# A vision transformer layer in split fp32r: token pieces, constants, Q's squares and the tail rearranged

**Trace summary.** The page is one execution under the profiler, slowest core; times in us unless marked ns, Lnnn a source line. Parts: engine busy times, 40 slices in busy tenths (PEclk is TensorE's granted clock), DMA queues, the critical chain, the costliest instruction groups (busy, mean ns, idle before and its releaser), DMA issues.

```text
span 158.2 us, 3327 instructions
## 1 busy us (share of the span) xinstructions
PE 145.9 (92%) x1193; PEld 130.7 (83%) x1194; DVE 111.6 (71%) x257; ACT 96.9 (61%) x223; POOL 84.4 (53%) x93
## 2 busy tenths in 40 slices
PE   6999898899999899998999999979999999999950
PEld 2779797799976679797978998969999999999940
DVE  0076879947587888979785546758768777688664
ACT  3084897497579796766789987215457445444511
POOL 6400089263447776999688385754534444434212
PEclk9999999999999999999999999999999999999995
DMA  5999999700033000303300000000000000000102
GB/s 171 290 369 242 247 278 228 202 0 4 2 99 99 2 4 0 99 4 102 104 0 0 4 2 0 6 0 0 0 0 4 0 0 0 4 2 0 39 17 56
DMA packets 4399, 10.60 MB, mean 67 GB/s; under 512 B 608, under 2 KB 1312, under 8 KB 4384
## 3 DMA queue, kind: packets, MB, share of 16 engines
q1 hardware_dynamic: 4384, 10.41, 23.5%
HBM read 9.96 MB, written 0.44 MB: 66 GB/s over the span
## 4 chain that ended last, share of the span: by engine, by line
PE 47%; DVE 16%; POOL 13%; issue 6%; ACT 6%; DMA 6%; SPq 3%; POOLq 0%; DVEq 0%; ACTq 0%
DMA stage<-w_qkv_b 6%; PE ps L1172 5%; PE ps L1173 4%; PE ps L1176 4%; PE ps L1174 4%; PE ps L1175 4%; POOL reg_w L350 3%; DVE reg_p L804 3%; PE ps L1328 2%; DVE reg_q L790 2%; POOL reg_p L380 2%; PE ps L1308 2%; SPq L296 2%; PE ps L1461 2%; PE ps L1424 2%
## 5 line engine op out<-in xcount | busy, mean ns | idle before, releaser
L350 POOL TENSOR_TENSOR reg_w<-stage,reg_w 128x768 fp32r<-128x768 f32 x12 | 22.8, 1917 | 22.7 <-ACT reg_w L469 14.3
L408 POOL TENSOR_TENSOR reg_r<-reg_q,reg_r 128x288 fp32r<-128x288 f32 x22 | 17.9, 816 | 22.2 <-ACT reg_r L642 22.2
L642 ACT ACTIVATE reg_r<-reg_q 128x288 fp32r<-128x288 f32 x24 | 10.6, 443 | 25.8 <-DVE reg_q L979 25.8
L958 DVE TENSOR_SCALAR reg_q<-ps,bup 128x288 f32<-128x288 f32 x24 | 12.4, 516 | 5.7 <-PE ps L1176 5.5
L979 DVE SCALAR_TENSOR_TENSOR reg_q<-reg_q 128x288 f32<-128x288 f32 x24 | 13.9, 580 | 2.8 <-ACT reg_q L634 0.6
L1172 PE MATMUL ps<-reg_r,reg_w 128*128 128x288 f32 x48 | 14.9, 311 | 0.0
L469 ACT ACTIVATE reg_w<-stage 128x768 fp32r<-128x768 f32 x14 | 11.8, 845 | 4.4 <-DMA stage<-w_qkv_a 1.4
L1173 PE MATMUL ps<-reg_r,reg_w 128*128 128x288 f32 x48 | 14.2, 295 | 0.0
L1176 PE MATMUL ps<-reg_r,reg_w 128*128 128x288 f32 x48 | 14.1, 295 | 0.0
L1174 PE MATMUL ps<-reg_r,reg_w 128*128 128x288 f32 x48 | 14.1, 294 | 0.0
L1175 PE MATMUL ps<-reg_r,reg_w 128*128 128x288 f32 x48 | 14.1, 294 | 0.0
(11 more groups left out here) (210 smaller groups left out, 468.6 us busy)
## 6 DMA issues: line engine op xcount, KB each, us to landing
reg_x<-xw_in SPq DMA_DIRECT2D x6, 416.0 KB, 6.2
stage<-w_gu_a SPq DMA_DIRECT2D x4, 384.0 KB, 4.9
stage<-w_gu_b SPq DMA_DIRECT2D x8, 192.0 KB, 3.7
stage<-w_qkv_a SPq DMA_DIRECT2D x3, 384.0 KB, 9.6
stage<-w_qkv_b SPq DMA_DIRECT2D x6, 192.0 KB, 9.6
stage<-w_down SPq DMA_DIRECT2D x3, 384.0 KB, 3.1
wout<-w_out SPq DMA_DIRECT2D x1, 576.0 KB, 13.2
out<-reg_q SPq DMA_DIRECT2D x6, 72.0 KB, 1.6
```

The source lines that it names most:

```text
L350: nc.gpsimd.tensor_tensor(dst[:, 1, :], raw, f(dst[:, 0, :]), ALU.subtract).then_inc(s_wlop, 1)
L408: nc.gpsimd.tensor_tensor(acts[:, n % NACT, 1], act_f[:, n % 4], f(acts[:, n % NACT, 0]), ALU.subtract).then_inc(s_alo, 1)
L958: nc.vector.tensor_scalar(upw[:, n % 4], ps[:, e_bank(n) + 1, 0:TH], bup1[:, c:c + 1], LIMIT + 1, ALU.add, ALU.min).then_inc(s_u, 1)
```

**Starting point.**

| what | value |
|---|---|
| time, median of 3 runs | 159.34 us (159.23 to 160.83) |
| the profiled execution, its own time | 160.0 us |
| its span, first to last instruction | 158.2 us |
| granted TensorE clock, mean | 0.988 |
| TensorE matmul busy | 145.9 us (92%), 1193 instructions |
| VectorE busy | 111.6 us (71%), 257 |
| ScalarE busy | 96.9 us (61%), 223 |
| GpSimd busy | 84.4 us (53%), 93 |
| DMA, 10.60 MB | mean 67 GB/s, nearly all before 33 us |

**Computes.**

```
x (16,96,96,3) -> patches of 16 -> 576 tokens x 768
h  = patches @ tok_W + tok_b                            # 576 x 192
q, k, v = split(h @ w_qkv.T) into 12 heads of 64        # norms of q and k are over the 12 heads
q = q * rsqrt(norm(q, axis=heads) + 1e-8);  k likewise
h  = layernorm(h + softmax(q k^T / scale[head]) v @ w_out.T + b_out)
logits = h @ Wr + br;  top 2 of 8 experts, softmax of the two
gu = min(h @ Wgu[e] + bgu[e], 7);  gate, up = gu[:192], max(gu[192:], -7)
act = (up + 1) * gate * sigmoid(1.702 gate)
out = layernorm(h + sum over the 2 experts of w_e * (act @ Wd[e] + bd[e]))
```

**Patch.**

- The token piece now holds its weights first. Piece 0 comes in two DMAs, the weights with the first half of the tokens, then the second half. Three pieces instead of two are multiplied natively. The fillers ahead go from 8 to 6, and the ones before the first Q units from 2 to 1.
- Of Q's second weight piece, 256 columns are split first, for the first two units; the rest follows the token evacuation.
- The identity, mask and row constants, and the low part of the router and bias weights, move from VectorE to GpSimd.
- For Q, VectorE scales and copies first; ScalarE then squares in place, in the PSUM banks, and VectorE adds the squares from there. The bank is free when the sum has been made.
- The router's five matmuls a tile become three (high and low parts side by side in 16 columns, added by VectorE); the bias product of the last 64 features takes one matmul instead of two.
- In the expert stage and the tail some steps are put in another order: one low part moves from VectorE to GpSimd, two scalings of the first half come before the last high part, and the last statistics interleave.

```
@@ -39,11 +39,12 @@
 TD = 96
-LAST_LO = 2 * NT - 2
+LAST_LO = 2 * NT - 1
 NACT = 6
...
 STG = 6
-NAT = 2
+NAT = 3
+WX = 2 * 128
 ACT_RAW = (6, 7)
@@ -124,9 +125,12 @@
         onehot = sb("onehot", [128, E * 128], f32r)
-        small_hi = sb("small_hi", [128, 16 + D], f32r)
-        small_lo = sb("small_lo", [128, 16 + D], f32r)
-        bd_hi, bd_lo = small_hi[:, 16:16 + D], small_lo[:, 16:16 + D]
+        small_s = sb("small_s", [128, 2 * (16 + D + DB)], f32r)
+        wr = small_s[:, :].rearrange("p (k n) -> p k n", k=2)
+        small_hi = small_s[:, 0:16 + D]
+        small_lo = small_s[:, 16 + D + DB:2 * (16 + D)]
+        bd_hi, bd_lo = small_hi[:, 16:16 + DA], small_lo[:, 16:16 + DA]
+        bd_tail = small_s[:, 16 + DA:16 + DA + 2 * DB]
         mask_l = sb("mask_l", [128, GRP], bf16)
@@ -144,6 +148,7 @@
         lg = sb("lg", [128, 8])
+        lgb = sb("lgb", [128, 8])
         top = sb("top", [128, 8])
@@ -183,8 +188,8 @@
         s_piece = [sem(f"s_piece{i}") for i in range(17)]
-        (s_small, s_wo, s_out, s_rows, s_onehot, s_rawa) = [
-            sem(n) for n in ("s_small", "s_wo", "s_out", "s_rows", "s_onehot", "s_rawa")]
+        (s_small, s_wo, s_out, s_rows, s_onehot, s_rawa, s_lgb, s_smlo, s_xb, s_w1hi, s_w1lo) = [
+            sem(n) for n in ("s_small", "s_wo", "s_out", "s_rows", "s_onehot", "s_rawa", "s_lgb", "s_smlo", "s_xb", "s_w1hi", "s_w1lo")]
         (s_filler, s_fill, s_sel, s_const, s_smprep, s_smhi, s_xhi, s_xlo, s_whi, s_wlod, s_wlop, s_tok, s_hthi, s_htlo, s_hb,
@@ -250,6 +255,8 @@
             kind, j = uses[n - 4]
+            if kind == "qk" and j < NP:
+                return (s_ssq, j) if j else (s_sq, 1)
             if kind == "qk" and j in ACT_RAW:
@@ -265,7 +272,7 @@
         def lg_col(g):
-            return LG_COL + 8 * (g == NTT - 1)
+            return LG_COL + 16 * (g == NTT - 1)
@@ -292,7 +299,9 @@
         def _(sp):
-            for c in range(NC):
+            sp.dma_start(xs[:, 0, 0:WX + TH], xw_in[0, :, 0:WX + TH]).then_inc(s_x[0], 16)
+            sp.dma_start(xs[:, 0, WX + TH:XW], xw_in[0, :, WX + TH:XW]).then_inc(s_xb, 16)
+            for c in range(1, NC):
                 sp.dma_start(xs[:, c], xw_in[c]).then_inc(s_x[c], 16)
@@ -331,18 +340,30 @@
+            def w_lo_full(k):
+
+                pool.wait_ge(*arrival(k))
+                pool.wait_ge(s_whi, k + 1)
+                c = 4 * P_WD.index(k)
+                raw = raw_piece(k).rearrange("p (c n) -> p c n", c=4)
+                nc.gpsimd.tensor_tensor(wd[:, c:c + 4, 256:384], raw[:, :, 0:DA], f(wd[:, c:c + 4, 0:DA]),
+                                        ALU.subtract).then_inc(s_wlop, 1)
+
+            def w_lo_tail(k):
+
+                c = 4 * P_WD.index(k)
+                raw = raw_piece(k).rearrange("p (c n) -> p c n", c=4)
+                nc.gpsimd.tensor_tensor(wd[:, c:c + 4, 192:256], raw[:, :, DA:D], f(wd[:, c:c + 4, 128:192]),
+                                        ALU.subtract).then_inc(s_wlop, 1)
+
             def w_lo(k):
...
                 if k in P_WD:
-                    c = 4 * P_WD.index(k)
-                    raw = raw.rearrange("p (c n) -> p c n", c=4)
-                    nc.gpsimd.tensor_tensor(wd[:, c:c + 4, 256:384], raw[:, :, 0:DA], f(wd[:, c:c + 4, 0:DA]),
-                                            ALU.subtract).then_inc(s_wlop, 1)
-                    nc.gpsimd.tensor_tensor(wd[:, c:c + 4, 192:256], raw[:, :, DA:D], f(wd[:, c:c + 4, 128:192]),
-                                            ALU.subtract).then_inc(s_wlop, 1)
+                    w_lo_full(k)
+                    w_lo_tail(k)
                 else:
@@ -356,6 +377,18 @@
+            pool.wait_ge(s_sel, 7)
+            nc.gpsimd.tensor_copy(ident_r[:, :], ident[:, :])
+            nc.gpsimd.tensor_tensor(rows2[:, :], ident[:, 0:2 * E], ident[:, 32:32 + 2 * E], ALU.add).then_inc(s_rows, 1)
+            nc.gpsimd.tensor_copy(mask_l[:, :], mask_lf)
+            nc.gpsimd.tensor_copy(mask_r[:, :], mask_rf).then_inc(s_const, 1)
+            pool.wait_ge(s_rows, 1)
+            nc.gpsimd.tensor_tensor(rows1[:, :], rows2[:, 0:E], rows2[:, E:2 * E], ALU.add).then_inc(s_rows, 1)
+            pool.wait_ge(s_smhi, 1)
+            nc.gpsimd.tensor_tensor(small_lo, sm[:, C_WR:C_BD + DA], f(small_hi[:, 0:16 + DA]),
+                                    ALU.subtract).then_inc(s_smlo, 1)
+            nc.gpsimd.tensor_tensor(bd_tail[:, DB:2 * DB], sm[:, C_BD + DA:C_SMALL], f(bd_tail[:, 0:DB]), ALU.subtract)\
+                .then_inc(s_smlo, 1)
             for k in range(2, 6):
@@ -431,12 +464,13 @@
             act_lo(0)
-            w_lo(16)
             act_lo(1)
...
             act_lo(3)
+            w_lo_full(16)
             act_lo(4)
+            w_lo_tail(16)
             act_lo(5)
@@ -472,32 +506,38 @@
             act.wait_ge(s_small, 16)
-            nc.scalar.activation(small_hi[:, :], sm[:, C_WR:C_SMALL], ACT.Copy).then_inc(s_smhi, 1)
-            w_hi(1)
-
+            nc.scalar.activation(small_hi, sm[:, C_WR:C_SMALL], ACT.Copy).then_inc(s_smhi, 1)
+            act.wait_ge(*arrival(1))
+            nc.scalar.activation(piece_dst(1)[:, 0, 0:256], raw_piece(1)[:, 0:256], ACT.Copy).then_inc(s_w1hi, 1)
...
+            nc.scalar.activation(piece_dst(1)[:, 0, 256:PD], raw_piece(1)[:, 256:PD], ACT.Copy).then_inc(s_whi, 1)
+
             def h_bias(t):
...
                 act.wait_ge(s_htlo, t + 1)
-                act.wait_ge(s_smprep, 4)
+                act.wait_ge(s_smprep, 3)
                 nc.scalar.activation(two(hb[:, t]), halves(4 + 2 * t), ACT.Identity,
...
             def square(m):
-                act.wait_ge(s_qk, m + 1)
-                if 4 <= m % NP:
-                    act.wait_ge(s_ssk if m >= NP else s_ssq, m % NP - 3)
-                elif m > NP:
-                    act.wait_ge(s_ssq, 5)
-                dst = ss[:, m // NP] if m % NP == 0 else sq[:, m % 3]
-                nc.scalar.activation(two(dst), halves(slot["qk", m]), ACT.Square).then_inc(s_sq, 1)
+                if m < NP:
+                    act.wait_ge(s_raw, m + 1)
+                else:
+                    act.wait_ge(s_qk, m + 1)
+                if m >= 10:
+                    act.wait_ge(s_ssk, m - 9)
+                if m % NP == 0:
+                    dst = two(ss[:, m // NP])
+                else:
+                    dst = halves(slot["qk", m]) if m < NP else two(sq[:, m % 3])
+                nc.scalar.activation(dst, halves(slot["qk", m]), ACT.Square).then_inc(s_sq, 1)
@@ -537,8 +577,8 @@
                     raw(m)
-                if m in (0, 1, 2, 3, 4):
-                    w_hi(m + 3)
+                if m in (1, 2, 3, 4, 6):
+                    w_hi({1: 3, 2: 4, 3: 5, 4: 6, 6: 7}[m])
             nc.scalar.activation(warm[:, :], sm[:, C_SCALE:C_SCALE + 1], ACT.Sqrt)
@@ -720,13 +760,16 @@
             act_hi(6)
+            expert(8)
             choose(3)
-            expert(8)
             act_hi(7)
...
                     act_hi(n - 1)
+                if n == 2 * NT - 1:
+                    z_scale(0)
+                    z_scale(1)
                 act_hi(n if n >= NT + 4 else n - 1)
@@ -736,9 +779,7 @@
                     z_evac()
-                if n == 2 * NT - 2:
-                    for i in range(3):
-                        z_scale(i)
+            z_scale(2)
             z_copy(1)
@@ -765,10 +806,10 @@
                                     ALU.add).then_inc(s_smprep, 1)
-            dve.wait_ge(s_smhi, 1)
-            nc.vector.tensor_tensor(small_lo[:, :], sm[:, C_WR:C_SMALL], f(small_hi[:, :]),
-                                    ALU.subtract).then_inc(s_smprep, 1)
-            w_lo(1)
+            dve.wait_ge(s_w1hi, 1)
+            dve.wait_ge(*arrival(1))
+            nc.vector.tensor_tensor(piece_dst(1)[:, 1, 0:256], raw_piece(1)[:, 0:256], f(piece_dst(1)[:, 0, 0:256]),
+                                    ALU.subtract).then_inc(s_w1lo, 1)
@@ -778,18 +819,16 @@
                                            op0=ALU.add, op1=ALU.subtract).then_inc(s_htlo, 1)
-            dve.wait_ge(s_sel, 7)
-            nc.vector.tensor_copy(ident_r[:, :], ident[:, :])
-            nc.vector.tensor_tensor(rows2[:, :], ident[:, 0:2 * E], ident[:, 32:32 + 2 * E], ALU.add).then_inc(s_rows, 1)
-            nc.vector.tensor_copy(mask_l[:, :], mask_lf)
-            nc.vector.tensor_copy(mask_r[:, :], mask_rf).then_inc(s_const, 1)
-
+            dve.wait_ge(s_whi, 2)
+            nc.vector.tensor_tensor(piece_dst(1)[:, 1, 256:PD], raw_piece(1)[:, 256:PD], f(piece_dst(1)[:, 0, 256:PD]),
+                                    ALU.subtract).then_inc(s_wlod, 1)
             def raw(m):
-                dve.wait_ge(s_sq, m + 1)
                 if m < NP:
+                    dve.wait_ge(s_qk, m + 1)
                     nc.vector.tensor_scalar(two(qk[:, m]), halves(slot["qk", m]), inv_scale[:, m:m + 1], None,
...
                 else:
+                    dve.wait_ge(s_sq, m + 1)
```

(92 more changed lines are left out.)

**Predicted.** TensorE, busy for 92% of the span, was taken to bound the kernel. Head 0.9, Q and K drain 0.7, middle and tail 0.4 and end 0.5 sum to 2.5 us off 159.34: 156.8 us, range 155.2 to 158.8.

**After the run.** The edit saved 3.0% of the run time.

The changed kernel took 155.08 us (154.46 to 155.18, 4 runs) beside 159.5 us for the kernel before on the same chip: a ratio of 0.970, with a 95% interval of 0.964 to 0.976. The forecast was 156.8 us with a range of 155.2 to 158.8 us.

A forecast was written before the change was run, and what follows sets the result against it.

The forecast's parts named there:

- 0.7 us for this stage: Q and K drain: VectorE falls to about 1.6 us a unit, TensorE's 1.4 us of waits mostly go; gain 0.7 us.
- 0.4 us for attention and experts: Middle and tail: ten router matmuls of about 0.24 us and two bias matmuls go, mostly hidden; estimate 0.4 us.
- 0.9 us for the head: Head: token stage ends about 0.5 us sooner, VectorE's chain after it shortens by about 0.4 us; 0.9 us.
- 0.5 us for the tail: End: TensorE's wait for the activation's low part goes and the three normalisations interleave; 0.5 us.
- a cheaper square sum: Q and K drain: a VectorE sum reading PSUM costs about 0.81 us, where it took 1.31 us beside a scaling copy.
- the longer hold of the banks: Q and K drain: each bank is held for copy, square and sum in series, against the gain; no separate size.
- TensorE's token stage by 0.5 us: Head: third native piece and half of piece 0 arriving alone end the token stage about 0.5 us sooner.
- The part of the shorter chain behind that: After the token stage: 256 columns apart and small constants on GpSimd shorten VectorE's chain by about 0.4 us.
- the matmuls that go: Middle and tail: ten router matmuls of about 0.24 us, overlapped with neighbours, and two bias matmuls; estimate 0.4 us.
- the low part of the last but one activation: End: TensorE's wait for the activation's low part, before its 150.58 us row, goes; part of 0.5 us.
- The interleaved statistics: End: the three normalisations interleave; part of the 0.5 us, with no size of its own.
- The strongest way to the other side: Fewer fillers raise TensorE's clock later, first native pieces at half speed; GpSimd work and bank hold eat the rest: 160.5 us.

**Why the prediction was right in its direction and too small in its size.**

**Main cause.** The kernel fell from 159.5 to 155.08 us chiefly because TensorE no longer waits while VectorE drains Q's units from PSUM: units 2 to 9 (Q's last four and K's first four) took TensorE 12.89 us before and 10.66 us after, 2.23 us of the 4.9 us of span. The next causes are two reorderings: the place of one weight split on GpSimd (1.14 us in the first experts, 1.11 us of it lost again when it alone was put back), and the earlier reading of the router's logits (0.60 us, lost again likewise). All in all these are 3.9 us of 4.9.

**Where the forecast failed.** It had two terms far too small: 0.7 us for this stage, where 2.23 us came, and 0.4 us for attention and experts, where 1.9 us came. Its other two were too large, 0.9 us for the head, where 0.46 us came, and 0.5 us for the tail, where 0.31 us came. These two errors hid 0.6 us of the first two, 3.0 us, which is chance and not foresight.

**The Q stage: 0.7 us forecast, 2.23 us measured.** The prediction named the right engine, VectorE, but the step from there to the gain failed in three ways.

First, it expected the gain from a cheaper square sum, 1.31 us down to about 0.81 us by reading PSUM. The 1.31 us are a mean of two kinds: three sums beside a running GpSimd operation took 1.65 to 1.74 us, two with GpSimd idle 0.74 and 0.75 us. With PSUM all five took about 0.75 us. Yet with everything changed but the sums reading SBUF, three of them at 1.67 us again, the stage lasted only 10.94 us. The PSUM sum with its longer hold of the banks is thus worth at most 0.28 us here. What made the other 1.95 us, scaling ahead of squaring, ScalarE's new order of the weight parts and the constants taken off VectorE, the prediction put at nothing in this stage; it counted the constants under the head alone.

Second, it sized the gain by the 1.4 us that the profile lists as TensorE's matmul wait for VectorE. But matmul records overlap their neighbours (0.30 us each, started every 0.13 us), so that a gap between two records is shorter than the time lost: the stage lasted 12.89 us where eight units without a wait take 10.66 us. The weight loads' waits of before showed more of it, 2.1 us (start, us, wait before, on the loads of the units):

```profile
25.32 0.19 PEld L1172 LDWEIGHTS ps<-hT,reg_w 128*128 128x128 f32 x1 [0.24 <-issue]
27.58 0.19 PEld L1172 LDWEIGHTS ps<-hT,reg_w 128*128 128x128 f32 x1 [0.92 <-DVE reg_q L790]
29.88 0.19 PEld L1172 LDWEIGHTS ps<-hT,reg_w 128*128 128x128 f32 x1 [0.94 <-DVE reg_q L790]
```

Third, it counted only half of that wait, and named the longer hold of the banks against the rest. In the changed kernel's profile the hold cost nothing. With eight fillers (matmuls without a use, ahead of the first data) instead of six and this stage's code the same, ScalarE waited longer for a weight piece in the profiled execution, and the hold cost 0.24 us (10.90 us for the stage).

**Why several parts were needed.** With the squares' part alone on the kernel before (the new order and the PSUM operand), the stage lasted 11.88 us, as an eight-column constant, left on VectorE beside a GpSimd subtraction, took 1.78 us. With the constants alone moved it lasted 12.89 us, no gain, since each scaling still waited for ScalarE's square. Over the whole kernel the PSUM operand was worth 0.6 to 1.1 us, the first against the execution with eight fillers and the second against the changed kernel's profile; without it the kernel took 156.35 us. How the 1.95 us divide between the order and the constants was not measured apart.

**The head: 0.9 us forecast, 0.46 us in the two profiles.** The prediction shortened TensorE's token stage by 0.5 us. That did not come: the last token matmul ended at 15.98 us, against 15.84 us before. And it did not see what ended last there: ScalarE evacuates the tokens behind the split of the second Q weight piece, which waits for its DMA. In the changed kernel that piece was taken up at 15.32 us, and the first Q units started 1.19 us later; with eight fillers it was taken up at 15.83 us, and they started again 1.19 us later, though TensorE had started its split pieces 0.40 us sooner (10.41 against 10.81 us). The part of the shorter chain behind that, forecast at 0.4 us, gave 0.30 us (3.15 to 2.85 us for the first two units). The third native piece and the halved first transfer were not undone apart.

**Attention and experts: 0.4 us forecast, about 1.9 us measured.** The prediction counted only the matmuls that go. It put the two reorderings at nothing, and they remove waits that the profile before showed: TensorE's product of probabilities and values waited 0.57 us for VectorE's logits, and a down projection 0.33 us for GpSimd and the spreading of an expert's weights 0.55 us for VectorE, which had itself waited 1.55 us for a square root queued on GpSimd behind the weight split (timeline of before):

```profile
74.61 0.78 PE L1328 MATMUL ps<-reg_p,reg_x 108*64 108x108 f32 x12 [0.57 <-DVE lg L922]
...
103.97 0.40 PE L1461 MATMUL ps<-reg_r 128*128 128x288 f32 x1 [0.33 <-POOL reg_r L408]
...
105.22 0.48 DVE L902 TENSOR_SCALAR reg_h<-ps,mv,rstd 128x192 f32<-128x192 f32 x1 [1.55 <-POOL rstd L386]
...
106.37 0.40 PE L1424 MATMUL ps<-w2T,onehot 128*128 128x288 f32 x1 [0.55 <-DVE reg_q L965]
```

With the logits' reading alone put back, the attention stage lasted 55.44 us instead of 54.84 us; with the weight split alone put back, the first five experts lasted 11.66 us instead of 10.55 us. The matmuls that went explain at most the 0.14 us left of the attention stage's 0.74 us.

**The tail: 0.5 us forecast, 0.31 us measured.** The wait for the low part of the last but one activation went, as argued (0.38 us). The interleaved statistics gave nothing: from the last transposes to the end 5.90 us, against 5.83 us.

**The strongest way to the other side** was a later rise of TensorE's clock with fewer fillers. It did happen, and cost nothing. In the changed kernel the passes of the native pieces started every 0.48 us, the pace of 1.2 GHz, until 6.31 us, and every 0.24 us, that of 2.4 GHz, behind that; before they had 0.24 us from the first. But among the four profiled executions with six fillers the slower passes were five, four, six and none, and TensorE's lead or lag there was swallowed by the wait for the weight piece: in all four, as with eight fillers, the first Q units started 1.19 us after ScalarE took that piece up. The moment of the rise thus varied. The Trainium skill says so too: "TensorE: Matmul & The Clock Gate", Part 1, calls it variable from run to run. The six-filler executions of this case agree.

**What to carry to other kernels.**

Where one engine starves TensorE over a row of equal units, size the gain as the length of the row minus the number of units times an undisturbed one, not by the listed gap. Keep VectorE's operations with two SBUF operands, however small, out of stages in which GpSimd runs long operations, or give them one operand in PSUM: here the sums then took 0.75 us instead of 1.65 us or more. But ask first what TensorE waits for: with the new order and the constants gone, the costlier sums lengthened the Q stage by no more than 0.28 us, and the whole kernel by 0.6 to 1.1 us. And read every reordering of a diff as a change of its own: look in the profile before for a wait whose releaser stands in an in-order queue behind what is being moved.

**What the runs showed of the hardware that was not expected.**

In these traces an elementwise VectorE operation of eight columns or more on two operands in SBUF, begun while a GpSimd operation ran, ended only after that one had (one of a single column, beside a GpSimd operation in the tail, did not wait). The eight-column addition took 1.78 us and ended 0.03 us after a GpSimd subtraction; the 576-column sum took 0.74 us with GpSimd idle, and 1.65 to 1.85 us with it at work, ending about 0.6 us after a GpSimd operation; the experts' product of 288 columns took 0.46 us with GpSimd idle, and in all nine cases beside it before the change ended 0.31 to 0.35 us after it. With one operand in PSUM the sum took 0.74 to 0.76 us always, with GpSimd at work for most of them. GpSimd is held too: three of its subtractions took 5.47 us beside PSUM sums and 6.51 us beside SBUF sums (timeline, the changed kernel and the one with squares through SBUF):

```profile
22.20 5.47 POOL L371 TENSOR_TENSOR reg_w<-stage,reg_w 128x768 fp32r<-128x768 f32 x3 [0.62 <-ACT reg_w L503]
```
```profile
22.52 6.51 POOL L371 TENSOR_TENSOR reg_w<-stage,reg_w 128x768 fp32r<-128x768 f32 x3 [0.62 <-ACT reg_w L503]
```

The Trainium skill's page "GPSIMD Engine Reference", 1. Specifications, says that GpSimd shares its SBUF interfaces with VectorE and that VectorE operations with two SBUF inputs contend for them. The trace agrees, and shows the size: up to a whole GpSimd operation for one VectorE operation.

The granted clock of the profile read 1.00 in the first microseconds, also in the executions with passes every 0.48 us: the pace of the matmuls showed the slower level there, not that column.
